# Order of the waits ahead of one instruction, in a chain of six attentions and two feed-forwards

**Profiler page.** How to read it: one execution, slowest core, us unless ns; L and a number is a source line. 1 busy time by engine, 2 the same in 40 slices (tenths; PEclk the granted TensorE clock), 3 DMA queues, 4 the chain that set the end, 5 groups by cost and what they waited for, 6 DMA issues and landing times.

```text
span 196.1 us, 3784 instructions; the slowest of 8 cores (181.8 to 196.1 us)
## 1 busy us (share of the span) xinstructions
PE 169.6 (86%) x1319; PEld 127.0 (65%) x1319; DVE 135.4 (69%) x428; ACT 117.4 (60%) x394; POOL 39.9 (20%) x66
## 2 busy tenths in 40 slices
PE   2598999999878379659779989999989999999994
PEld 1285676665446236436569968898666676679893
DVE  6269998699877698897975775628377678963100
ACT  0413995289316999668469902792677248984140
POOL 7111002210132235316034211100403110022100
PEclk9999999999999976996999888888888888888888
DMA  5729663359926194000000000000000000000000
GB/s 99 206 93 290 196 187 94 142 158 298 308 114 184 48 312 136 0 0 0 3 3 3 0 0 0 3 2 0 0 3 0 0 2 3 0 3 0 0 27 27
DMA packets 7306, 14.44 MB, mean 74 GB/s; under 512 B 1016, under 2 KB 5624, under 8 KB 6904
## 3 DMA queue, kind: packets, MB, share of 16 engines
q1 hardware_dynamic: 6704, 13.85, 23.5%
q10 hardware_dynamic: 584, 0.36, 0.8%
HBM read 13.95 MB, written 0.26 MB: 72 GB/s over the span
## 4 chain that ended last, share of the span: by engine, by line
PE 66%; DVE 13%; ACT 10%; DMA 4%; issue 3%; POOL 1%; ACTq 0%; DVEq 0%
PE ps L812 13%; PE ps L631 10%; PE ps L827 9%; PE ps L795 7%; PE ps L743 6%; PE ps L728 5%; ACT prob L929 5%; PE ps L664 4%; PE ps L762 4%; DMA weights<-in_attention_weights 4%; PE ps L678 2%; ACT prob L932 2%; DVE neg_max_raw L1159 2%; DVE probT L1210 2%; PE ps L711 2%
## 5 line engine op out<-in xcount | busy, mean ns | idle before, releaser
L932 ACT ACTIVATE prob<-ps,neg_max 128x128 f32<-128x128 f32 x128 | 35.0, 410 | 2.4 <-DVE neg_max L1170 1.2
L929 ACT ACTIVATE prob<-ps,neg_max,d_score 128x128 f32<-128x128 f32 x64 | 28.4, 480 | 6.0 <-DVE neg_max L1168 5.8
L1159 DVE TENSOR_REDUCE neg_max_raw<-ps 128x4 f32<-128x512 f32 x40 | 26.3, 681 | 3.0 <-PE ps L728 2.9
L812 PE MATMUL ps<-hT,w 128*128 128x128 f32 x192 | 25.8, 301 | 0.6 <-ACT hT L905 0.6
L812 PEld LDWEIGHTS ps<-hT,w 128*128 128x128 f32 x192 | 25.3, 216 | 1.4 <-issue 1.3
L1334 POOL TENSOR_TENSOR rstd<-moments,power 128x1 f32<-128x1 f32 x14 | 7.8, 558 | 65.2 <-DVE moments L1067 65.2
L631 PE MATMUL ps<-hT,weights 128*128 128x128 f32 x128 | 19.1, 298 | 1.9 <-DVE hT L1142 1.3
L743 PE MATMUL ps<-ident,prob 128*128 128x128 f32 x128 | 20.3, 296 | 0.4 <-ACT prob L932 0.4
L631 PEld LDWEIGHTS ps<-hT,weights 128*128 128x128 f32 x128 | 17.3, 207 | 4.6 <-issue 4.1
L743 PEld LDWEIGHTS ps<-ident,prob 128*128 128x128 f32 x128 | 15.3, 148 | 4.6 <-ACT prob L932 2.1
L827 PE MATMUL ps<-w,prob 128*128 128x256 f32 x64 | 17.8, 438 | 0.0
(11 more groups left out here) (134 smaller groups left out, 279.1 us busy)
## 6 DMA issues: line engine op xcount, KB each, us to landing
weights<-in_attention_weights SPq DMA_DIRECT2D x5, 768.0 KB, 9.0
w<-in_L_xattn_ff_w SPq DMA_DIRECT2D x1, 2048.0 KB, 12.2
w<-in_L_xattn_w SPq DMA_DIRECT2D x2, 1024.0 KB, 10.9
rvec<-in_row_constants SPq DMA_DIRECT2D x1, 1664.0 KB, 9.8
weights<-in_attention_weights SPq DMA_DIRECT2D x48, 32.0 KB
w<-in_L_xattn_ff_w SPq DMA_DIRECT2D x1, 1024.0 KB, 16.8
weights<-in_attention_weights SPq DMA_DIRECT2D x2, 256.0 KB, 7.4
prob<-in_ctx SPq DMA_DIRECT2D x2, 128.0 KB, 5.0
```

The source lines that it names most:

```text
L812: last = pe.matmul(dst[:, j * S:(j + 1) * S], w1[f.index][:, kt, c0:c0 + P], hT[b][:, kt, :], start=(kt == 0), stop=(kt == KT - 1))
L929: last = act.activation(prob[b][:, h, :], src, ACT.Exp, bias=bias, scale=d_score[:, i:i + 1], accum_out=sums[b][:, h:h + 1])
L932: last = act.activation(prob[b][:, h, :], src, ACT.Exp, bias=bias)
L1159: dve.tensor_reduce(dst[b][:, hs], heads_of(chunk_bank(b, c)), AX_X, ALU.max, negate=True).then_inc(done[b], 1)
```

**Timings so far.**

| what | value |
|---|---|
| median of 3 runs | 187.83 us |
| span of the profiled execution (slowest core, core 5) | 196.1 us |
| spans of the other cores | 181.8 to 195.6 us |
| granted TensorE clock of core 5 / of die 0 (median) | 0.889 / 0.963 |
| busy: TensorE / VectorE / ScalarE / GpSimd | 86% / 69% / 60% / 20% |
| chain that ended last: TensorE / VectorE / ScalarE / DMA / issue | 66% / 13% / 10% / 4% / 3% |
| instructions | 3784 |

**Computes.**

```python
x = rmsnorm(x + attn(rmsnorm(x), rmsnorm(ctx), batch_mask), g_out)          # attention 0
x = layernorm(x + attn(x, ctx, mask_weights))                               # attention 1
x = x + attn_q(ln(x), ln(x))        # attention 2: q, k, v and softmax rounded to 8 bits
x = x + attn_q(ln(x), ctx)          # attention 3: the same
h, g = split(ln(x) @ ff_w1 + b1);   x = x + (h * gelu(g)) @ ff_w2 + b2      # gated feed-forward
x = x + attn(ln(x), ctx)            # attention 4
x = x + attn(ln(x), ln(x), pair_mask)                                       # attention 5
x = x + gelu(ln(x) @ w1 + b1) @ w2 + b2                                     # feed-forward
```

**Change tried.** In eleven places with two or three waits ahead of one instruction, their order is changed. No wait is added or dropped, and no instruction moves against another. In `keys` and `values_of_tokens` the order changes only where keys and values come from the tokens themselves.

```diff
--- before.py
+++ after.py
@@ -647,19 +647,25 @@
 
             def keys(t, c, b):
                 a = PASSES[t]
-                pe.wait_ge(weights_loaded[a.index] if t > 0 else keys_loaded, 16)
+                if a.kv == "self":
+                    source_ready(a, b)
                 if t == 0:
                     pe.wait_ge(ctx_turned[b], 1)
                 elif a.kv == "ctx" and ATTENTIONS[a.index - 1].summed:
 
                     pe.wait_ge(inv_kept[b], HALVES * (SUMMED.index(a.index - 1) + 1))
-                source_ready(a, b)
+                pe.wait_ge(weights_loaded[a.index] if t > 0 else keys_loaded, 16)
+                if a.kv != "self":
+                    source_ready(a, b)
                 features(lambda mt: k_out(b)[:, mt * S:(mt + 1) * S], a, 1, source(a, b), range(KT)).then_inc(k_mm[b], 1)
 
             def values_of_tokens(t, c, b):
                 a = PASSES[t]
+                if a.kv == "self":
+                    source_ready(a, b)
                 pe.wait_ge(weights_loaded[a.index] if t > 0 else values_loaded, 16)
-                source_ready(a, b)
+                if a.kv != "self":
+                    source_ready(a, b)
                 for kt in range(KT):
                     last = pe.matmul(v_out(b), source(a, b)[:, kt, :], weights[:, a.index, 2, kt, :], start=(kt == 0), stop=(kt == KT - 1))
                 last.then_inc(v_mm[b], 1)
@@ -682,18 +688,18 @@
 
                 a = PASSES[t]
                 if c == 0:
+                    pe.wait_ge(h_ready[b], KT * (t + 1))
                     pe.wait_ge(weights_loaded[a.index], 16)
-                    pe.wait_ge(h_ready[b], KT * (t + 1))
                 features(lambda mt: q_out(a, b, mt), a, 0, hT[b], [c]).then_inc(q_mm[b], 1)
 
             def mask(t, c, b):
 
                 a = PASSES[t]
                 if a.mask == "batch":
+                    pe.wait_ge(q_ready[b], KT * (a.index + 1))
                     pe.wait_ge(consts_ready, 1)
                     pe.wait_ge(k_ready[b], KT * (a.index + 1))
                     values_out(a, b)
-                    pe.wait_ge(q_ready[b], KT * (a.index + 1))
                     for r in range(STRIPS):
                         strip = slice(r * STRIP, (r + 1) * STRIP)
                         pe.matmul(chunk_bank(b, r), strip_row[strip, :], batch_bias[strip, b, :].unsqueeze(1).broadcast_to([STRIP, CH, S]),
@@ -717,11 +723,11 @@
             def score(t, kt, b):
 
                 a = PASSES[t]
-                if kt == 0 and not a.mask:
-                    values_out(a, b)
                 if kt == 0:
                     pe.wait_ge(q_ready[b], KT * (a.index + 1))
                     pe.wait_ge(k_ready[b], KT * (a.index + 1))
+                if kt == 0 and not a.mask:
+                    values_out(a, b)
                 q = (qT_q if a.quantised else qT)[b]
                 for r in range(STRIPS):
                     strip = slice(r * STRIP, (r + 1) * STRIP)
@@ -789,8 +795,8 @@
 
             def project_out(t, c, b):
                 a = PASSES[t]
+                pe.wait_ge(att_evac[b], sum(HALVES if other.summed else 1 for other in ATTENTIONS[:a.index + 1]))
                 pe.wait_ge(out_loaded[a.index], 16 * HALVES * CH)
-                pe.wait_ge(att_evac[b], sum(HALVES if other.summed else 1 for other in ATTENTIONS[:a.index + 1]))
                 for kt in range(KT):
                     last = pe.matmul(y_out(b), attT[b][:, kt, :], weights[:, a.index, 3, kt, :], start=(kt == 0), stop=(kt == KT - 1))
                 last.then_inc(projected[b], 1)
@@ -818,12 +824,12 @@
 
             def down(t, g, b):
                 f = PASSES[t]
-                if g == 0 and f.gated:
-
-                    pe.wait_ge(gate_done[b], MG // MS)
                 for m in range(g * MG, (g + 1) * MG):
                     if m % MS == 0:
                         pe.wait_ge(hidden_done[b], (MT * f.index + m) // MS + 1)
+                    if m == 0 and f.gated:
+
+                        pe.wait_ge(gate_done[b], MG // MS)
                     last = pe.matmul(down_out(f, b), hidden[b][:, m, :], w2[f.index][:, m, :], start=(m == 0), stop=(m == MT - 1))
                 last.then_inc(down_mm[b], 1)
 
@@ -1265,9 +1271,9 @@
 
             def project_out(t, c, b):
                 a = PASSES[t]
+                dve.wait_ge(projected[b], a.index + 1)
                 if a.bias:
                     dve.wait_ge(biased[b], t)
-                dve.wait_ge(projected[b], a.index + 1)
                 dve.tensor_tensor(x[b][:, :], y_out(b), x[b][:, :], ALU.add).then_inc(y_done[b], 1)
 
             def gain(t, c, b):
@@ -1281,13 +1287,13 @@
                 a = PASSES[t]
                 if a.post == "rms":
 
+                    dve.wait_ge(rstd_done[b], ROUNDS["post", t] + 1)
                     dve.wait_ge(rows_loaded, 16)
-                    dve.wait_ge(rstd_done[b], ROUNDS["post", t] + 1)
                     dve.scalar_tensor_tensor(out=x[b][:, :], in0=x[b][:, :], scalar=rstd[b][:, 0:1], in1=row("L0_xattn_g_out"),
                                              op0=ALU.mult, op1=ALU.mult).then_inc(z_ready[b], 1)
                     return
+                dve.wait_ge(rstd_done[b], ROUNDS["post", t] + 1)
                 dve.wait_ge(post_gained[b], 1)
-                dve.wait_ge(rstd_done[b], ROUNDS["post", t] + 1)
                 dve.scalar_tensor_tensor(out=x[b][:, :], in0=gained[b][:, :], scalar=rstd[b][:, 0:1], in1=row("L1_xattn_ln_b"),
                                          op0=ALU.mult, op1=ALU.add).then_inc(x_final[b], 1)
 
@@ -1302,8 +1308,8 @@
 
             def down(t, c, b):
                 f = PASSES[t]
+                dve.wait_ge(down_mm[b], MT // MG * (f.index + 1))
                 dve.wait_ge(biased[b], t)
-                dve.wait_ge(down_mm[b], MT // MG * (f.index + 1))
                 dve.tensor_tensor(x[b][:, :], down_out(f, b), x[b][:, :], ALU.add).then_inc(ff_y[b], 1)
 
             def mask_keep(t, c, b):
```

**Outcome.** Change in run time: -0.50%.

The kernel takes 187.14 us after the change (median of 7 runs, 186.32 to 187.60) against 187.98 us before (median of 7). The ratio is 0.9950, with a 95% interval of 0.9932 to 0.9967: 0.84 us less. The forecast was 186.9 us.

A forecast was written before the change was run, and what follows sets the result against it. TensorE, busy 86% of the span, was taken to bound the kernel, with hand-overs setting the end where the change acts. TensorE's 0.9 us and VectorE's 0.4 us made 1.3 us; two thirds, 0.9 us, gave 186.9 us, range 186.2 to 187.6 us.

The forecast's parts named there:

- The discount: Whole kernel: batches share engines in fixed order, so only two thirds of 1.3 us reaches the end, 0.9 us.
- The wait that is written first stands in the instruction: Engine queues: later-written waits stand ahead as separate steps; a late one among them costs its handling after the release.
- About nine TensorE hand-overs: TensorE on the last-ending chain (L631, L699, L728, L795, L812): about nine hand-overs at 0.10 us each, 0.9 us.
- Eight VectorE additions: VectorE additions L1271 and L1307, eight times on the chain: 0.02 us step and one gap go, 0.05 us each, 0.4 us.
- One reason for that discount: Between 103 and 145 us: the chain has nearly no idle TensorE, so not all the gain reaches the end.
- The other side: At `score`, waits apart not yet met; clock 1% lower over last 60 us adds 0.6 us: 188.3 us; slower, chance 0.08.

**Why the prediction of the time was right, and which of its steps were off.**

The main cause of the measured 0.84 us is the handling time behind a late wait that stands apart: it is 0.10 us per hand-over on TensorE and 0.07 us on VectorE, on hand-overs that lie on the chain. This was shown by swapping only the order of a late and a long-met wait at seven other stages of the changed kernel: with the late wait apart it took 189.03 us, with the met one apart 187.25 us, with the same instructions. The last part of the attentions, from the seventh to the last of the twelve sums (VectorE's additions to `x` at the end of an attention), has nearly the same length on cores with mean clocks from 0.945 to 0.980 (71.77 to 71.88 us before the change). It shows 0.87 us of these 1.78 us (72.20 against 71.33 us), and 0.47 us of the gain of the change (71.80 to 71.33 us). How the rest of the 0.84 us divides between shorter hand-overs and a clock that is granted more often is open.

That the forecast came so near, 0.9 us for 0.84 us, is in part luck. The discount that brings 1.3 us to 0.9 us rests on a loss that the trace doesn't show, and the time of the whole kernel is not that exact: in a later round this order of waits, with more met waits apart, gained 1.54 us (187.25 beside 188.79 us).

- *The wait that is written first stands in the instruction, and a late one among the others costs its handling.* Right. Before, the output projection on TensorE started 0.14 us after its release and VectorE's addition 0.09 us; after, they start 0.04 and 0.02 us after it. Of the Trainium skill, Perfetto Trace Analysis (Identifying Dependency Chains) says that separate EventSemaphore instructions may be inserted ahead of an instruction that waits on several engines. This trace agrees: such a step stood in VectorE's queue for 0.02 us ahead of the addition, and is off the chain after the change. For an instruction that only the sequencer handles, the same page of the Trainium skill (Sequencer-only Instruction) has the sequencer fetch and decode the next one only after it has executed and pushed its update. The 0.07 us more on VectorE would fit that order, if the step is such an instruction; no run here shows that or takes the 0.07 us apart.
- *About nine TensorE hand-overs at 0.10 us, 0.9 us.* Right in size for eight of the nine, which went from 0.14 us to 0.04 or 0.05 us; the ninth gave nothing (last point). With the order of TensorE's waits alone, the part from the first to the last attention sum took 140.08 us on a core at full clock, against 140.92 us before, 0.84 us less (one core each), and the kernel took 187.83 us beside 188.79 us. Two of the nine lie ahead of the first sum; smaller hand-overs that were not counted make up for them: on the chain of core 1 one went from 0.09 to 0.05 us, one from 0.08 to 0.03 us, one from 0.07 to 0.02 us and one from 0.77 to 0.70 us.
- *Eight VectorE additions at 0.05 us, 0.4 us.* A little low: the hand-over went from 0.09 to 0.02 us, 0.07 us each, and VectorE's waits alone took 0.48 us off the same part. The 0.02 us step and both gaps around it went, all but 0.02 us, and not one gap only. The time of that kernel (188.65 beside 188.79 us, interval of the ratio 0.9956 to 1.0032) is too rough to show it; the trace shows it, with a median of 0.18 us less in the last 72 us of the attentions.
- *A third of the 1.3 us would be lost, because the two batches share the engines.* This is the step that is not borne out. The time moved by 0.84 us, near the 0.9 us that it gave, but the trace doesn't show a loss of that kind. On cores of mean clock 0.98 1.07 to 1.32 us came off between the first and the last attention sum, and in the later stretch the two halves add up (0.18 and 0.29 us alone, 0.47 us together). The time of the slowest core also holds the first transfers (the first sum comes at 25.8 to 30.3 us, depending on core and run) and the clock of each core, and its interval, 0.62 to 1.28 us, holds the 0.9 us and most of the 1.07 to 1.32 us. That the discount was needed is not shown. In the last feed-forward, where TensorE has no idle time, nothing came off (12.49 us from the last attention sum to the last sum, before and after); there the reason given for the discount holds.
- *One reason for that discount: between 103 and 145 us the chain has nearly no idle TensorE.* Wrong for the end of that stretch. On core 1 the distance between the attention sums around the first feed-forward is 19.16 us before and 19.09 us after, so little was gained there, but the next distance, to the sum at 140.68 us before, went from 23.22 to 22.98 us. The trace has 0.21 us of these 0.24 us at the end of the attention: the scores follow 0.02 us after their release instead of 0.07 us, the output projection 0.05 us instead of 0.14 us, and the addition 0.02 us instead of 0.09 us.
- *The other side: waits now apart at the scores that are not yet met, and a clock that falls sooner, for 188.3 us.* The first came, once, at no added cost. At the first scores of the first 8-bit attention the work on keys and values ends 0.31 us after the queries, and the hand-over is 0.13 us before the change and 0.14 us after it. It is the one of the nine that gave nothing. At later scores, where the queries end last, it went from 0.09 to 0.05 us. The clock did not fall sooner but was granted more: the medians by die are 0.967 and 0.981 after, against 0.963 on die 0 before. The sum for this side was wrong too: 0.6 us for a lower clock is less than the 0.9 us of the hand-overs, and together they give 187.5 us; 188.3 us would need hand-overs that return next to nothing.

The chain of core 1 at the first scores of the first 8-bit attention, before (VectorE's work on the values ends at 60.99 us):

```profile
60.99 0.13 issue
61.12 0.40 PE ps L728 x8
```

and after (it ends at 60.80 us):

```profile
60.80 0.14 issue
60.94 0.40 PE ps L734 x8
```

**What to carry to other kernels.**

Where one instruction waits for several semaphores, look in the chain of waits for hand-overs that are longer than those of stages with one wait, and write the wait that ends last first. Here it was worth 0.07 to 0.10 us for each hand-over on the chain, 0.5% of the time, and nothing in the last feed-forward, where TensorE had no idle time. Waits that had been met stood apart at no cost that shows: with 136 more of them in the whole kernel the last 72 us between attention sums stayed within 0.03 us, so it is not worth work to remove them.

The same reading of the changed kernel finds a place that was left out. Ahead of the product of the first feed-forward on VectorE the wait for TensorE's `up` is still written second (L1303), and on core 0 that hand-over, on the chain at 124.43 us, takes 0.09 us with its 0.02 us step of the queue. Swapping these two waits was not tried.

**What the runs showed of the hardware that was not expected.**

A wait of 0.77 us ahead of the scores, for which the chain named nothing, got its cause from the trace of the kernel after. Core 1 before has:

```profile
82.25 0.77 issue
83.02 0.42 PE ps L728 x8
```

and after, at the same place:

```profile
82.45 0.02 issue
82.48 0.38 ACT q_int L918
82.85 0.02 issue
82.88 0.24 DVE qT_q L1157
83.11 0.04 issue
83.16 0.43 PE ps L734 x8
```

The time from the end of the queries' matmuls to the scores is 0.70 us there, and it is the rounding of the queries on ScalarE and their widening on VectorE. Before, the late wait stood apart, and the view put the idle time down to "issue". A long "issue" ahead of an instruction with several waits can be a true dependence in hiding. The second surprise is how exact such stretches are: 72 us of work that eight cores do by themselves agree within 0.06 us after the change, where whole runs of one kernel differ by over 1 us (186.32 to 187.60 us).
